# AND blocks of a DLRM tower: the sum of the remaining fields moved from accumulating gathers to VectorE

### What is the reference?

```python
x_not = jnp.take(field_vectors, not_idx, axis=1)
t = jnp.tanh(jax.nn.relu(x_not @ Wn1 + bn1) @ Wn2 + bn2)
iv = field_vectors.at[:, not_idx, :].set(t)

def pair_fuse(pairs, W1, b1, W2, b2):
    v = jnp.concatenate([jnp.take(iv, pairs[:, 0], axis=1), jnp.take(iv, pairs[:, 1], axis=1)], axis=-1)
    return jax.nn.relu(v @ W1 + b1) @ W2 + b2
and_out = pair_fuse(and_pairs, Wa1, ba1, Wa2, ba2)
or_out = pair_fuse(or_pairs, Wo1, bo1, Wo2, bo2)
processed = jnp.zeros((num_fields,)).at[and_pairs.reshape(-1)].set(1.0).at[or_pairs.reshape(-1)].set(1.0)
remaining = 1.0 - processed
sum_res = and_out.sum(axis=1) + or_out.sum(axis=1) + jnp.einsum('bfh,f->bh', iv, remaining)
z = sum_res / (and_pairs.shape[0] + or_pairs.shape[0] + remaining.sum())
...
h = jnp.concatenate([z, dense_ctx], axis=1)
h = jnp.maximum(h @ W_top1 + b_top1, 0.0)
h = jnp.maximum(h @ W_top2 + b_top2, 0.0)
y = h @ W_top3
```

### What does the change do?

A part of a rest row is one field's contribution. Parts are gathered into two buffers of their own. An index of weight 0 is out of bounds, so that the gather skips its rows and leaves the buffer as it was, and VectorE multiplies every part by its weight, 0 or 1, and adds it up. Two parts belong to each of 20 steps of a block. VectorE takes them behind each hidden group, and the last 8, with the last rest row, behind all hidden groups. Pair rows have two buffers in place of four, the order of the 20 rows and the slots in which they are split are changed, and one of the two buffers for split halves moves to `rows`. The extra rows of zeros at the end of the table and of `t_rows` are gone. In the last NOT block, the SP queue issues two of the AND weight slices before the block's last transposes and two after them; the kernel before issued all four ahead of them. GpSimd gathers the four tiles of that stretch in another order.

```diff
@@ -51,7 +51,7 @@
 
-ROWS = 4
+ROWS = 2
 TILES_AND = 2 * AND_PAIRS * RT
@@ -62,12 +62,13 @@
 
-AND_ORDER = ([("pair", n) for n in range(8)] + [("rest", 0), ("rest", 1)]
-             + [("pair", n) for n in range(8, TILES_AND)] + [("rest", 2), ("rest", 3)])
+AND_ORDER = ([("pair", n) for n in range(7)] + [("rest", 0)] + [("pair", n) for n in range(7, 12)] + [("rest", 1)]
+             + [("pair", n) for n in range(12, TILES_AND)] + [("rest", 2), ("rest", 3)])
 PAIR_AT = {n: r for r, (kind, n) in enumerate(AND_ORDER) if kind == "pair"}
 REST_AT = {t: r for r, (kind, t) in enumerate(AND_ORDER) if kind == "rest"}
-SPLITS_AT = [(0, 1), (2,), (3,), (4,), (5,), (6,), (7,), (8, 9),
-             (10, 11), (12,), (13,), (14,), (15,), (16,), (17,), (18, 19)]
+SPLITS_AT = [(0, 1), (2,), (3,), (4,), (5,), (6, 7), (8,), (),
+             (9, 10), (11,), (12, 13), (14,), (15,), (16,), (17,), (18,)]
+
 
@@ -79,11 +80,11 @@
 FIRST_AT = (1, 2, 3, 5)
-SECOND_AT = (1, 3, 5, 6)
+SECOND_AT = (2, 3, 4, 5)
 
 PARTS = F + NOTS
 PARTS_BLOCK = PARTS * RT
-PARTS_AT = [range(n // 8 * 20 + min(n % 8 * 3, 20), n // 8 * 20 + min(n % 8 * 3 + 3, 20)) for n in range(TILES_AND)]
+PARTS_STEP = 2
 
...
@@ -193,14 +193,16 @@
         not_halves = [wt_area[:, s, :].bitcast(fp16) for s in range(RT)]
-        pair_rows = [rows[:, 0, :], rows[:, 1, :], wt_area[:, 0, :], wt_area[:, 1, :]]
-        and_halves = [halves[:, :], wt_area[:, 2, :].bitcast(fp16)]
+        or_rows = [rows[:, 0, :], rows[:, 1, :]]
+        pair_rows = [wt_area[:, 0, :], wt_area[:, 1, :]]
+        and_halves = [halves[:, :], rows[:, 0, :].bitcast(fp16)]
         or_halves = [halves[:, :]] + [rem_area[:, s, :].bitcast(fp16) for s in range(3)]
         bnb = rows[:, 0, :]
         side_row = side[:, :, :].rearrange("p a n -> p (a n)")
         seen = [rows[:, 1, :], side_row]
         copied = [rows[:, 1, :], side_row]
-        sums = [side_row, wt_area[:, 3, :]]
+        parts = [rows[:, 1, :], side_row]
+        sums = [wt_area[:, 2, :], wt_area[:, 3, :]]
         wt1ds, dens = side[0:D, 0, :], side[0:D, 1, :]
...
@@ -287,7 +290,6 @@
                         sp.dma_start(token[q:q + 1, :], consts[0:1, :]).then_inc(s, 16)
-                    sp.dma_start(t_rows[NOTS * B:NOTS * B + P, :], table[ALL_ROWS:ALL_ROWS + P, :]).then_inc(zero_in, 16)
             sp.wait_ge(rem_ready, 17)
@@ -334,16 +336,18 @@
             job_load(last, 2)
-            for t in range(RT):
+            for t in range(RT - 1):
                 turn_next(last, 1, t)
             sp.wait_ge(job_stored, 16 * (1 + KT))
             first_slice(0)
+            turn_next(last, 1, RT - 1)
+            first_slice(1)
             job_store(last, 2)
             job_load(last, 3)
-            for m in range(1, KT // 2):
-                first_slice(m)
             for t in range(RT):
                 turn(not_halves[t], turned_not[t], R0_AND - RT + t, 1, t)
+            for m in range(2, KT // 2):
+                first_slice(m)
             job_store(last, 3)
@@ -400,13 +404,13 @@
 
-            def table_rows(buf, tile, slot):
-                gather(pair_rows[buf], table, ALL_ROWS - 1,
+            def table_rows(into, buf, tile, slot):
+                gather(into[buf], table, ALL_ROWS - 1,
                        stage[:, tile // RT, tile % RT, C_PX + slot:C_PX + slot + 1]).then_inc(x_in[buf], 16)
 
-            def fresh_rows(buf, tile, slot, landed):
+            def fresh_rows(into, buf, tile, slot, landed):
                 hold(x_in[buf], landed)
-                gather(pair_rows[buf], t_rows, NOTS * B - 1,
+                gather(into[buf], t_rows, NOTS * B - 1,
                        stage[:, tile // RT, tile % RT, C_PT + slot:C_PT + slot + 1]).then_inc(row_in[buf], 16)
@@ -477,13 +481,10 @@
                             hold(t_stored[s], 16 * (1 + NOTS * RT // 2))
-                        first_fresh(0)
-                        first_fresh(1)
+                        for t in range(RT):
+                            first_fresh(t)
                     over_partitions(X_JOB + 1, 1, asked + 3 - (1 if last and j == 1 else 0), i, 3 * NOTS)
-                    if last and j == 1:
-                        first_fresh(2)
-                        first_fresh(3)
-                    else:
+                    if not (last and j == 1):
                         next_rows(3)
@@ -503,24 +504,19 @@
                 hold(t_stored[s], T_STORES)
-            hold(zero_in, 16)
             hold(rem_ready, 33)
 
             def add_part(i, p):
 
-                t, f = 2 * (p // (2 * PARTS)) + p % 2, p % (2 * PARTS) // 2
-                if f == 0:
-                    hold(taken, i * R_AND + (R0_AND + REST_AT[(t + 2) % RT] + 1 - (R_AND if t < 2 else 0)))
-                else:
-                    hold(sum_in[t % 2], i * (16 * PARTS * RT // 2) + 16 * (t // 2 * PARTS + f))
-                source, rows_in = (table, ALL_ROWS + P) if f < F else (t_rows, NOTS * B + P)
-                pool.indirect_dma_start(sums[t % 2], None, source,
-                                        bass.IndirectOffsetOnAxis(ap=stage[:, 0, t, C_REM + f:C_REM + f + 1], axis=0),
-                                        bounds_check=rows_in - 1, oob_is_err=True,
-                                        compute_op=ALU.add if f else ALU.bypass).then_inc(sum_in[t % 2], 16)
+                t, f = p // PARTS, p % PARTS
+                hold(part_done, i * PARTS_BLOCK + max(p, 1))
+                source, rows_in = (table, ALL_ROWS) if f < F else (t_rows, NOTS * B)
+                gather(parts[p % 2], source, rows_in - 1,
+                       stage[:, 0, t, C_REM + f:C_REM + f + 1]).then_inc(part_in[p % 2], 16)
 
             with pool.Fori(0, BLOCKS) as i:
                 hold(taken, i * R_AND + R0_AND)
+                hold(part_done, i * PARTS_BLOCK + 1)
                 pool.tensor_copy(stage[:, 0, :, :], idx[:, bass.ds(i * RT, RT), :]).then_inc(staged, 1)
@@ -531,19 +527,26 @@
                     hold(taken, i * R_AND + (R0_AND + (PAIR_AT[n - ROWS] + 1 if n >= ROWS else 0)))
-                    table_rows(n % ROWS, *place(n))
+                    table_rows(pair_rows, n % ROWS, *place(n))
+
+                def finish(n):
+                    fresh_rows(pair_rows, n % ROWS, *place(n), i * (16 * TILES_AND // ROWS) + 16 * (n // ROWS + 1))
 
                 begin(0)
-                for n in range(TILES_AND):
-                    if n + 1 < TILES_AND:
-                        begin(n + 1)
-                    for p in PARTS_AT[n][:2]:
+                begin(1)
+                finish(0)
+                finish(1)
+                for k in range(PARTS_BLOCK // PARTS_STEP):
+                    if 1 <= k < TILES_AND - 1:
+                        finish(k + 1)
+                    if k + 2 < TILES_AND:
+                        begin(k + 2)
+                    for p in range(k * PARTS_STEP, (k + 1) * PARTS_STEP):
                         add_part(i, p)
-                    fresh_rows(n % ROWS, *place(n), i * (16 * TILES_AND // ROWS) + 16 * (n // ROWS + 1))
-                    for p in PARTS_AT[n][2:]:
-                        add_part(i, p)
 
             used = BLOCKS * TILES_AND // ROWS
+            hold(emptied[1], EMPTIED_AND)
+            hold(part_done, 1 + BLOCKS * PARTS_BLOCK)
             with pool.Fori(0, BLOCKS) as i:
...
@@ -860,7 +863,7 @@
                     else:
-                        act.wait_ge(sum_in[n % 2], i * (16 * PARTS * RT // 2) + 16 * PARTS * (n // 2 + 1))
+                        act.wait_ge(part_done, i * PARTS_BLOCK + (1 + (n + 1) * PARTS))
                         src, scale = sums[n % 2], rem_up[:, bass.ds(i + 1, 1)]
@@ -883,6 +886,7 @@
                       scale=top_pair[:, bass.ds(i + 1, 1)]).then_inc(act_freed, 1)
+                split_row(R_AND - 1)
                 act.wait_ge(act_freed, i * G_AND + (G0_AND + G_AND))
@@ -940,6 +944,7 @@
             dve.sem_inc(seen_done, 1)
+            dve.sem_inc(part_done, 1)
             dve.sem_inc(h_split, 1)
...
@@ -1039,16 +1043,15 @@
 
-                for q, (rows_in, a, b) in enumerate(((ALL_ROWS, 0, F), (NOTS * B, F, F + NOTS))):
-                    zero, dst = zero_row[:, q:q + 1], rem_f[:, :, a:b]
-                    step(V.tensor_scalar(zero, batch_no[:, 0:1], float(rows_in), None, ALU.add))
-                    if q == 0:
-                        step(V.tensor_scalar(dst, loc, zero, None, ALU.subtract))
+                step(V.tensor_copy(rem_w[:, :], weight))
+                for dst, index, a, b in ((rem_f[:, :, 0:F], loc, 0, F), (rem_f[:, :, F:F + NOTS], None, F, F + NOTS)):
+                    if index is None:
+                        for j in range(NOTS):
+                            step(V.tensor_scalar(dst[:, :, j], batch_no, float(j * BLOCK - SKIP), None, ALU.add))
                     else:
-                        for j in range(NOTS):
-                            step(V.tensor_scalar(dst[:, :, j], batch_no, float(j * BLOCK), zero, ALU.add, ALU.subtract))
```

(43 more changed lines are left out.)

### What does the profiler show before the change?

The page is one execution under the profiler, slowest core; times in us unless marked ns, Lnnn a source line. Parts: engine busy times, 40 slices in busy tenths (PEclk is TensorE's granted clock), DMA queues, the critical chain, the costliest instruction groups (busy, mean ns, idle before and its releaser), DMA issues.

```text
span 2388.4 us, 25733 instructions
## 1 busy us (share of the span) xinstructions
PE 2136.9 (89%) x9264; PEld 946.0 (40%) x9264; DVE 827.6 (35%) x1139; ACT 538.8 (23%) x637; POOL 660.4 (28%) x585
## 2 busy tenths in 40 slices
PE   8999999999999777868995979598868999999999
PEld 3444444444444333323442434243323434444443
DVE  7555765665566321221123012310221121211212
ACT  1742332232233111111211121111211211111111
POOL 0013332322233244333443344344431010101100
PEclk9999999999999989988998999899888999999999
DMA  8438758767877999998999999999999151624405
GB/s 318 125 133 262 223 190 258 214 215 217 238 216 213 258 264 199 176 154 155 211 177 169 138 201 171 167 147 182 195 144 342 39 116 51 114 71 79 106 27 96
DMA packets 413652, 416.16 MB, mean 174 GB/s; under 512 B 342448, under 2 KB 342704, under 8 KB 405508
## 3 DMA queue, kind: packets, MB, share of 16 engines
q0 software_dynamic: 76032, 222.39, 40.3%
q1 hardware_dynamic: 332052, 169.27, 33.1%
q10 hardware_dynamic: 5504, 23.63, 2.6%
HBM read 339.58 MB, written 50.95 MB: 164 GB/s over the span
## 4 chain that ended last, share of the span: by engine, by line
DMA 45%; PE 30%; issue 10%; DVE 9%; POOL 2%; ACT 2%; SPq 1%; POOLq 1%; DVEq 0%; ACTq 0%
PE mm L574 23%; DMA side<-in_table,stage 16%; DMA Wt<-in_table,stage 15%; DMA Wt<-t_rows,stage 5%; PE mm L584 5%; DMA rows<-in_table,stage 5%; DVE piece L1063 2%; DVE part_max L1063 1%; PE tl L716 1%; DMA X<-Wt 1%; SPq L265 1%; DVE rowmax L1063 1%; DVE Wt L1143 1%; PE tl L710 1%; ACT Wt L732 1%
## 5 line engine op out<-in xcount | busy, mean ns | idle before, releaser
L574 PE MATMUL mm<-X,W 128*128 128x512 f16 x6144 | 1354.3, 383 | 118.3 <-DMA X<-Wt 75.1
L574 PEld LDWEIGHTS mm<-X,W 128*128 128x128 f16 x6144 | 604.5, 99 | 867.7 <-issue 113.8
L574 PE MATMUL mm<-W,Hb 128*128 128x512 f16 x1536 | 336.4, 381 | 11.6 <-ACT acc L839 9.3
L574 PE MATMUL mm<-Hb,Fw 128*128 128x512 f16 x768 | 190.2, 408 | 97.6 <-DVE Hb L1348 81.1
L400 POOL DMA_INDIRECT rows<-in_table,stage x128 | 129.6, 1012 | 452.0 <-DVE X L1143 171.4
L574 PEld LDWEIGHTS mm<-W,Hb 128*128 128x128 f16 x1536 | 150.6, 98 | 196.1 <-ACT acc L839 10.3
L1179 DVE TENSOR_TENSOR Hb<-tmp,Hb 128x512 f16<-128x512 f32 x128 | 88.4, 691 | 361.9 <-ACT tmp L908 331.7
L574 PEld LDWEIGHTS mm<-Hb,Fw 128*128 128x128 f16 x768 | 77.6, 103 | 207.4 <-DVE Hb L1348 91.3
L517 POOL DMA_INDIRECT side<-in_table,stage x64 | 95.3, 1489 | 220.4 <-DMA side<-in_table,stage 147.0
L517 POOL DMA_INDIRECT Wt<-in_table,stage x64 | 95.2, 1488 | 153.8 <-DMA Wt<-in_table,stage 139.3
L400 POOL DMA_INDIRECT side<-in_table,stage x64 | 76.4, 1194 | 177.7 <-DVE piece L1063 163.8
(11 more groups left out here) (186 smaller groups left out, 1378.4 us busy)
## 6 DMA issues: line engine op xcount, KB each, us to landing
X<-in_pair_w SPq DMA_DIRECT2D x16, 1024.0 KB
pair_split<-X SPq DMA_DIRECT2D x16, 1024.0 KB
t_rows<-acc ACTq DMA_DIRECT2D x32, 512.0 KB
W<-pair_split SPq DMA_DIRECT2D x16, 1024.0 KB, 11.5
W<-in_wn SPq DMA_DIRECT2D x2, 4096.0 KB, 17.0
X<-in_w2ta SPq DMA_DIRECT2D x8, 512.0 KB, 13.5
X<-in_w2to SPq DMA_DIRECT2D x8, 512.0 KB, 3.2
rem_split<-halves SPq DMA_DIRECT2D x8, 512.0 KB
```

Source lines behind the costliest of these rows:

```text
L574: last = pe.matmul(bank, a(pa), b(pb), start=(n == 0), stop=(n == 3 * len(pairs) - 1))
```

### How fast was the old version?

| | before |
|---|---|
| runs | 2390.17, 2418.36, 2420.73 us |
| middle of the three | 2418.36 us |
| profiled execution, its own time | 2390.17 us |
| its span in the trace | 2388.4 us |
| granted TensorE clock, mean | 0.951 |
| busy: TensorE / VectorE / ScalarE / GpSimd | 2136.9 / 827.6 / 538.8 / 660.4 us |

### What did the forecast say?

It took TensorE in the AND blocks to be waiting, 186 us idle, behind gathers on full DMA engines. From the profiled 2390 us, 100 idle and 5 for clock and slices gave 2285, put at 2290 us, 8 in 10 between 2235 and 2360.

### Did it help?

Change in run time: -5.6%.

The kernel after took 2241.73 us, the middle of 12 runs (2235.28 to 2259.34); the kernel before, over 12 runs, 2419.39 us (2364.55 to 2453.46). The ratio is 0.944 (95% interval 0.939 to 0.948). The ratio leaves out runs of the kernel before that lie over 1.5% above its fastest, which is why it is nearer to 1 than the quotient of the two middle values, 0.927. Every run of the kernel after is shorter than every run of the kernel before. The profiled execution took 2242.20 us (span 2240.4), against 2390.17 us (span 2388.4).

The account below looks back on a forecast made before the run.

Parts of the forecast that it names:

- the two causes named: AND blocks: fewer gathers with data and no serial chain of accumulating gathers; together 100 of 186 us idle TensorE go.
- the four fifths of the gathers that no longer carry data: AND blocks: only 32 of 160 gathers keep data, so four fifths of that DMA traffic goes; no separate time given.
- the end of the serial chain: AND blocks: 160 accumulating gathers, landing one after the other at 1.5 us of GpSimd each, stop; no separate time given.
- the stall at the block starts: End of an AND block: last parts, splits and store take 33 us against 16 us of matmuls; TensorE idles 16 to 17 us.
- late gathers hold up the splits: AND blocks: splits wait in order for gathers, so TensorE waits 81 us for hidden sums and 75 us for transposed rows.
- 160 more VectorE passes: AND blocks: passes of about 1.28 us, some 51 us a block, fit two under each 10.5 us group of 48 matmuls.
- The idle time left: AND blocks: 84 to 88 of TensorE's 186 us idle stay and 100 go.
- 5 us for the rest: AND blocks: allowance for TensorE's other idle time, added to the 16 to 17 us idle a block.
- The steadier clock and the later slices: Steadier TensorE clock, and AND weight slices issued behind the first transposes: 5 us more gain together.
- The way to a slower kernel: AND blocks: skipped gathers land in about 8 us like real ones, near 250 us a block, 2450 us; chance 0.05.

### Why was the prediction right, and which terms were too small?

The forecast was 2290 us with a range of 2235 to 2360, faster by over 2%; measured were 2241.7 us. Direction and bottleneck were right, and the time lies 7 us above the low end of the range. Of the two causes named, one is enough by itself, the other has no part in the gain, and a third was not seen.

- **What the main cause is.** The 16 DMA engines were the limit of the AND blocks, and the change takes work from them. Their busy share times the length of the stage estimates that work: 0.99 of 969 us, about 960 us, in the kernel before, and 0.61 of 812 us, about 495 us, in the kernel after. The matmuls of the stage need 747 us at the full clock. So TensorE had to wait for the DMA engines before the change, and no longer has to after it.
- **Which part of the change relieved them.** There are two, and either is enough. With the accumulation alone replaced by a plain gather in the kernel before, same bytes and same order, the engines' work fell to about 707 us and the time from 2412.3 to 2210.3 us. With the rows of weight 0 alone skipped in the kernel before, the sums still accumulated, the work fell to about 497 us and the time to 2182.0 us. Each brings the work under TensorE's 747 us, and what comes second adds little: in the changed kernel, where nothing accumulates, skipping the rows brought 2281.8 down to 2241.7 us, 40 us. How the gain divides between the two therefore depends on which is taken first.
- **What the prediction said of it.** It held that the gain comes from the four fifths of the gathers that no longer carry data, and from the end of the serial chain. The first is borne out. The second is not: both variants of the kernel before that were just named keep the gathers of a sum one behind the other, and they are faster than the changed kernel.
- **What it did not see.** An accumulating gather costs the DMA engines about twice the time of a plain one. Put back into the changed kernel, with all gathers carrying data, the accumulation raised the engines' work in the AND blocks from about 717 to 963 us and the time from 2281.8 to 2475.2 us. The forecast needed no such price, since its sum counts only the idle time that would be left once the engines are relieved. That they were relieved by enough was assumed and not worked out, and in this it was lucky.
- **What the rest of the change costs.** With all gathers carrying data and all but eight accumulating, the new structure (two pair buffers for four, parts through VectorE, the last of them late) took 2475.2 us, 84 us more than the kernel before on the same chip. Which of the three costs the 84 us while the engines are full was not tested. The lighter gathers pay for it: 193 us for the accumulation, and then 40 us for the skipped rows. Once the rows are skipped, nearly all that is left of the cost is the stall at the block starts: the AND blocks took 812 us in the changed kernel, 765 us with that stall taken away, and 764 us in the kernel before with the rows skipped.
- **Why full DMA engines stalled TensorE.** The prediction said that late gathers hold up the splits of ScalarE and VectorE, and these the hidden groups. That was so. In 466 us of AND blocks of the kernel before, ScalarE waited 304 us for the landing of pair rows; in the kernel after, in the same 466 us, its two longest such waits add up to 152 us. TensorE's idle time before the top groups fell from 97.6 us, 81.1 of them waits for VectorE's hidden sums, to 1.2 us, with VectorE twice as busy. The waits of the kernel before between 1084 and 1550 us (us in total, times, longest):

```profile
ACT halves L732 <- DMA Wt<-t_rows,stage: 100.8, 7, 32.2
ACT Wt L732 <- DMA rows<-t_rows,stage: 96.7, 8, 24.6
...
ACT halves L732 <- DMA rows<-t_rows,stage: 61.9, 6, 14.8
ACT Wt L732 <- DMA Wt<-t_rows,stage: 44.6, 4, 12.8
...
PE mm L574 <- DVE Hb L1348: 41.3, 8, 13.0
```

- **160 more VectorE passes fit.** Given as 1.28 us each, measured 1.285 us. With the stalls at the block starts taken away, a block ran in 187 us, TensorE idle for 0.35 us of it at most, with all passes in it.
- **The stall at the block start.** Forecast 16 to 17 us a block, because the last parts and the last rest row outlast the top groups; measured 14.1, 13.3, 12.6 and 16.1 us, the last of them a wait for weight slices that stand behind the last store on the queue. With TensorE no longer waiting for the last two rest rows, the kernel took 2198.3 us, 43 us less.
- **The terms that were too small.** The idle time left was put at 84 to 88 us, and 58 were left: 56 at the block starts where 64 to 68 were given, and 2 in place of the "5 us for the rest" of each block, 20 in all. From 182 us that is a gain of 124 us where 100 were given. The steadier clock and the later slices were given 5 us together. The same 3457 matmuls went from 787 to 754 us of busy time, 33 us, as the clock granted rose from 0.90 to 0.96, so the term for clock and slices together was over six times too small. The slices gave nothing that shows: with the last NOT block as before, the changed kernel took 2242.5 us. With 124 + 33 in place of 105, less the 9 us lost outside the AND blocks, which no run explains, the sum is the 148 us between the two profiled executions.
- **The way to a slower kernel.** It rested on a skipped gather taking 8 us to land, like one with data, which was to give 250 us a block and 2450 us. In the trace of the kernel after a skipped one takes 2.1 to 2.4 us, one with data 5.2 us. Its working doesn't hold either: 8 us with two in flight are 4 us a part, not 5.2. With all gathers carrying data a block took 208 us; only with the accumulation put back as well did it take 257 us, and the kernel 2475 us.

The clock was an avoidable miss. The profile before had 432 matmuls of the OR stage in 93.35 us without a gap, so 3457 need 747 us; the AND blocks showed 787 us, and most of that difference was to be had once TensorE was kept busy. What goes with an idle time stands in the timeline of TensorE before, where groups of three matmuls wait for VectorE:

```profile
1290.16 0.82 PE L574 MATMUL mm<-Hb,Fw 128*128 128x512 f16 x3 [0.41 <-DVE Hb L1348]
1303.06 1.46 PE L574 MATMUL mm<-Hb,Fw 128*128 128x512 f16 x3 [12.08 <-DVE Hb L1348]
```

After 0.41 us of idle time three matmuls take 0.82 us at a granted clock of 1.00, which is 2.4 GHz; after 12.08 us they take 1.46 us at 0.50, which is 1.2 GHz. The mean of 0.90 over the AND blocks is a mix of such stretches. The stalls at the block starts cost clock too: behind one of 12 to 14 us the next 768 matmuls took 168 us, and 165.9 us with the stall taken away.

On the accumulation, the Trainium skill, "DMA: Bandwidth & Descriptors", section "Rules for kernel authors", says that an accumulating DMA reads its destination and writes it later. The measurements fit that, but don't show the read itself: each gather of 512 KB took 1.5 or 1.7 us more of all 16 engines, with no packet or byte more in the profile. The same section asks to wait for the earlier DMA before another accumulates onto the same bytes. That is the serial order of the kernel before; no run here dropped it.

### What carries over to other kernels?

Before moving an accumulating gather's sum to a compute engine, change only the operation of the DMA and only the rows that it carries, each in a run of its own: here skipping the empty rows alone, in the old structure, took 2182 us, 60 us less than the change with its extra buffers and passes, and the plain operation alone 2210 us. Set the work of the DMA engines (share times length of the stage) beside what TensorE needs at the full clock: once it is well below, taking away more brings little. When a queue's engine time looks too long for its bytes, ask what the packets do besides moving them. And where work is moved to the end of a block, look for a semaphore that makes the next block wait for it without needing it: loosening one wait was worth 43 us.

### What did the hardware show that was not expected?

- An accumulating gather of 128 rows of 4 KB costs 1.5 to 1.7 us more of all 16 DMA engines than a plain one, with the same packets (76032) and megabytes (222.39) in the profile. Plain gathers with data cost 1.6 us more than skipped ones: in the changed kernel the queue took 743 us (32.7% of 2272.9) with them and 538 us (24.0% of 2240.4) without, over 128 gathers. Accumulating ones with data cost 3.3 us more than skipped ones, about twice as much: in the kernel before the queue took 963 us (40.3% of 2388.4) with them and 544 us (24.9% of 2185.2) without, over 128.
- It costs GpSimd more as well. In the kernel before, the issue of an accumulating gather took 1.49 us in the mean; with the accumulation left out the same gathers took 1.09 us:

```profile
L517 POOL DMA_INDIRECT side<-in_table,stage x64 | 69.9, 1092 | 179.0 <-DMA side<-in_table,stage 99.8
```

- A skipped row is still a packet. In the changed kernel the gather queue counts 76032 packets, as many as with all gathers carrying data. But 16384 more of the program's packets, 128 gathers of 128 rows, are under 512 bytes (358816 for 342432), and 67 MB fewer are moved:

```profile
DMA packets 413621, 348.60 MB, mean 156 GB/s; under 512 B 358816, under 2 KB 359072, under 8 KB 405492
...
q0 software_dynamic: 76032, 155.34, 24.0%
```
